# A recurrence in sweeps: the state by halves into the history, TensorE by input half into four banks, the steps written out

## The edit

The history gets one more slot of 256 lanes in front, so that slot 0 holds the start of a sweep and slot t + 1 the state after step t. VectorE writes each new state there, one feature half at a time, with a signal for each half; the separate tiles `state` and `start`, and ScalarE's copy, are gone. TensorE takes the input half q in the outer loop and the output half m in the inner one, waits for each input half, and accumulates into a PSUM bank of its own for each group and output half. ScalarE and GpSimd signal and wait by half. The loop over the 32 steps is written out in the program, in place of a loop on the engines; the loop over sweeps stays. `wg` moves into the tail of the enlarged `xy` tile.

```diff
-        pred = ps("pred", [P, 2, 512])
+        pred = ps("pred", [P, 2, DH, 512])
@@ vector
-                        mine.add(nc.vector.tensor_copy(lanes_of(start, g)[:, m, :, 1:CHUNKS],
-                                                       lanes_of(state, g)[:, m, :, 0:CHUNKS - 1]))
-                mine.wait(vec)
-                for g in range(2):
-                    nc.vector.tensor_copy(state[:, g, :, :], start[:, g, :, :]).then_inc(state_ready[g], 1)
-                with vec.Fori(0, S) as t:
...
-                        vec.wait_ge(free_ready[g], n * S + t + 1)
-
-                        vec.wait_ge(stored[g], n * S + t + 1)
-                        nc.vector.tensor_tensor(state[:, g, :, :], free[:, g, :, :], bent[:, g, :, :],
-                                                ALU.subtract).then_inc(state_ready[g], 1)
+                        mine = slice(g * B // 2, (g + 1) * B // 2)
+                        nc.vector.tensor_copy(chunks(slot(hist, 0), m)[:, mine, 1:CHUNKS],
+                                              chunks(slot(hist, S), m)[:, mine, 0:CHUNKS - 1]).then_inc(state_ready[g], 1)
+                for t in range(S):
+                    for g in range(2):
+                        vec.wait_ge(pred_ready[g], n * S + t + 1)
+                        nc.vector.tensor_tensor(bent[:, g, :, :], pred[:, g, :, 0:GL], lanes(gain, t, g), ALU.mult).then_inc(bent_ready[g], 1)
+                        vec.wait_ge(bent_ready[g], n * S + t + 1)
+                        for m in range(DH):
+                            vec.wait_ge(free_ready[g], n * (DH * S) + DH * t + m + 1)
+                            nc.vector.tensor_tensor(lanes(hist, t + 1, g)[:, m, :], free[:, g, m, :], bent[:, g, m, :],
+                                                    ALU.subtract).then_inc(state_ready[g], 1)
@@ tensor
-                        pe.wait_ge(state_ready[g], n * (S + 1) + t + 1)
-                        for m in range(DH):
-                            for q in range(DH):
-                                ins = nc.tensor.matmul(pred[:, g, m * GL:(m + 1) * GL], k["wr"][:, q, m * P:(m + 1) * P],
-                                                       state[:, g, q, :], start=(q == 0), stop=(q == DH - 1))
+                        for q in range(DH):
+                            pe.wait_ge(state_ready[g], n * STATES + DH * t + q + 1)
+                            for m in range(DH):
+                                ins = nc.tensor.matmul(pred[:, g, m, 0:GL], k["wr"][:, q, m * P:(m + 1) * P],
+                                                       lanes(hist, t, g)[:, q, :], start=(q == 0), stop=(q == DH - 1))
@@ scalar
-                        nc.scalar.copy(at_step(hist, g, t), state[:, g, :, :]).then_inc(stored[g], 1)
+                            act.wait_ge(state_ready[g], n * STATES + DH * t + m + 1)
+                            nc.scalar.activation(kept[:, g, m, :], lanes(hist, t, g)[:, m, :], ACT.Copy,
+                                                 scale=k["keep"][:, m:m + 1]).then_inc(kept_ready[g], 1)
@@ gpsimd
-                        ins.then_inc(free_ready[g], 1)
+                            nc.gpsimd.tensor_tensor(free[:, g, m, :], kept[:, g, m, :], lanes(drive, t, g)[:, m, :],
+                                                    ALU.add).then_inc(free_ready[g], 1)
```

More of the change, by code:

```diff
@@ L116, in normalise_and_gate @@
         xn = sb("xn", [P, 2, 4, D])
-        wg = sb("wg", [P, DH, D])
+        wg = k["wg"]
         xnT_ps = ps("xnT_ps", [P, 2, DH, SPAN])
@@ L241, in _, with slot, chunks @@
             over_spans(pe, body)
-def lanes_of(ap, g):
-    return ap[:, g, :, :].rearrange("p m (b c) -> p m b c", c=CHUNKS)
+def slot(hist, t):
+    return hist[:, :, t * LANES:(t + 1) * LANES]
+def chunks(ap, m):
+    return ap[:, m, :].rearrange("p (b c) -> p b c", c=CHUNKS)
 def always(eng):
@@ L255, in unless, with sweep @@
     return lambda eng: eng.If(eng.value_load(flag[:], min_val=0, max_val=P) != P)
[L258 to L268, removed]
+def sweep(nc, k, name, count, when=always):
+    hist, drive, gain = k["hist"], k["drive"], k["gain"]
+    lanes = lambda a, t, g: a[:, :, t * LANES + g * GL:t * LANES + (g + 1) * GL]
+    S, STATES = STEPS, DH * (STEPS + 1)
     with ExitStack() as ctx:
@@ L275, in sweep @@
         bent = sb("bent", [P, 2, DH, GL])
-        pred = ps("pred", [P, 2, 512])
-        own = sem("own")
+        pred = ps("pred", [P, 2, DH, 512])
         state_ready = [sem(f"state_ready{g}") for g in range(2)]
@@ L281, in sweep @@
         pred_ready = [sem(f"pred_ready{g}") for g in range(2)]
-        stored = [sem(f"stored{g}") for g in range(2)]
+        bent_ready = [sem(f"bent_ready{g}") for g in range(2)]
         block = ctx.enter_context(nc.Block())
-        TURN = 2
         @block.vector
@@ L288, in _ @@
             with when(vec), vec.Fori(0, count) as n:
-                mine = Steps(own, n * (4 + TURN * S))
                 for g in range(2):
                     for m in range(DH):
-                        mine.add(nc.vector.tensor_copy(lanes_of(start, g)[:, m, :, 1:CHUNKS],
-                                                       lanes_of(state, g)[:, m, :, 0:CHUNKS - 1]))
-                mine.wait(vec)
-                for g in range(2):
-                    nc.vector.tensor_copy(state[:, g, :, :], start[:, g, :, :]).then_inc(state_ready[g], 1)
@@ L298, in _ @@
-                with vec.Fori(0, S) as t:
-                    turn = Steps(own, n * (4 + TURN * S) + 4 + t * TURN)
+                        mine = slice(g * B // 2, (g + 1) * B // 2)
+                        nc.vector.tensor_copy(chunks(slot(hist, 0), m)[:, mine, 1:CHUNKS],
+                                              chunks(slot(hist, S), m)[:, mine, 0:CHUNKS - 1]).then_inc(state_ready[g], 1)
+                for t in range(S):
                     for g in range(2):
                         vec.wait_ge(pred_ready[g], n * S + t + 1)
-                        turn.add(nc.vector.tensor_tensor(bent[:, g, :, :], pred[:, g, 0:DH * GL].rearrange("p (m c) -> p m c", m=DH),
-                                                         at_step(gain, g, t), ALU.mult))
-                        turn.wait(vec)
-                        vec.wait_ge(free_ready[g], n * S + t + 1)
-                        vec.wait_ge(stored[g], n * S + t + 1)
-                        nc.vector.tensor_tensor(state[:, g, :, :], free[:, g, :, :], bent[:, g, :, :],
-                                                ALU.subtract).then_inc(state_ready[g], 1)
+                        nc.vector.tensor_tensor(bent[:, g, :, :], pred[:, g, :, 0:GL], lanes(gain, t, g), ALU.mult).then_inc(bent_ready[g], 1)
[4 more added lines that the diff above has]
+                                                    ALU.subtract).then_inc(state_ready[g], 1)
@@ L312, in _ @@
                 for g in range(2):
-                    vec.wait_ge(state_ready[g], (n + 1) * (S + 1))
-                    vec.wait_ge(stored[g], (n + 1) * S + 1)
+                    vec.wait_ge(state_ready[g], (n + 1) * STATES)
         @block.tensor
@@ L318, in _ @@
             with when(pe), pe.Fori(0, count) as n:
-                with pe.Fori(0, S) as t:
+                for t in range(S):
                     for g in range(2):
-                        pe.wait_ge(state_ready[g], n * (S + 1) + t + 1)
-                        for m in range(DH):
-                            for q in range(DH):
-                                ins = nc.tensor.matmul(pred[:, g, m * GL:(m + 1) * GL], k["wr"][:, q, m * P:(m + 1) * P],
-                                                       state[:, g, q, :], start=(q == 0), stop=(q == DH - 1))
+                        for q in range(DH):
[3 more added lines that the diff above has]
+                                                       lanes(hist, t, g)[:, q, :], start=(q == 0), stop=(q == DH - 1))
                         ins.then_inc(pred_ready[g], 1)
@@ L330, in _ @@
         def _(act):
[L331 to L337, removed]
             with when(act), act.Fori(0, count) as n:
[L339 to L342, removed]
+                for t in range(S):
                     for g in range(2):
-                        act.wait_ge(state_ready[g], n * (S + 1) + t + 2)
-                        keep_state(g)
-                        nc.scalar.copy(at_step(hist, g, t), state[:, g, :, :]).then_inc(stored[g], 1)
+                        for m in range(DH):
+                            act.wait_ge(state_ready[g], n * STATES + DH * t + m + 1)
+                            nc.scalar.activation(kept[:, g, m, :], lanes(hist, t, g)[:, m, :], ACT.Copy,
+                                                 scale=k["keep"][:, m:m + 1]).then_inc(kept_ready[g], 1)
         @block.gpsimd
@@ L351, in _ @@
             with when(pool), pool.Fori(0, count) as n:
-                with pool.Fori(0, S) as t:
+                for t in range(S):
                     for g in range(2):
                         for m in range(DH):
```

(38 more changed lines are left out.)

## The computation

```python
x = layernorm(x0)                                  # (4, 2048, 256)
keep = sigmoid(decay); away = 1 - keep
z = sigmoid(x @ Wg.T + bg)
def step(h, inp):                                  # over the 2048 positions
    x_t, z_t = inp
    error = x_t - (h @ Wr.T + br)
    h_new = keep * h + away * (z_t * error)
    return h_new, h_new
y = layernorm(scan(step, zeros)) * ln_w + ln_b
x = x0 + y @ Wo.T + bo
x = x + attention(layernorm(x)) + top-2-of-8 experts(layernorm(x))
```

## Baseline

| what | value |
|---|---|
| median of three runs | 2987.49 us |
| the profiled execution's own time, and its span | 2995.34 us, 2994.0 us |
| first and last start of the recurrence's matmuls (L325) | 115.1 us, 430.0 us |
| granted TensorE clock, mean of the execution | 0.967 |
| busy in 225 to 300 us: PE, PEld | 64.64, 58.94 us of 75 |
| busy in 225 to 300 us: DVE, ACT, POOL | 53.45, 58.36, 57.52 us of 75 |

### Profiler output for the unedited kernel

The page is one execution under the profiler, slowest core; times in us unless marked ns, Lnnn a source line. Parts: engine busy times, 40 slices in busy tenths (PEclk is TensorE's granted clock), DMA queues, the critical chain, the costliest instruction groups (busy, mean ns, idle before and its releaser), DMA issues. The chain is left out here.

```text
span 2994.0 us, 50156 instructions
## 1 busy us (share of the span) xinstructions
PE 2737.8 (91%) x17696; PEld 1272.4 (42%) x17696; DVE 1169.3 (39%) x2469; ACT 2341.7 (78%) x3176; POOL 325.2 (11%) x564
## 2 busy tenths in 40 slices
PE   5888878679999999799999987999999979999999
PEld 2577767533333334333333344333333343333333
DVE  7877778632222224422222235222222252222222
ACT  2577773369998996589999965989999749998998
POOL 0377764200000001000000010000000000000000
PEclk9999999789999999899999998999999989999999
DMA  3000004660403003703040028040400171304000
GB/s 117 4 0 0 0 32 153 206 121 1 54 10 60 1 15 108 159 1 54 1 69 1 15 73 184 10 55 1 68 1 8 57 191 26 54 1 54 1 8 22
DMA packets 78298, 149.55 MB, mean 50 GB/s; under 512 B 9817, under 2 KB 39769, under 8 KB 73369
## 3 DMA queue, kind: packets, MB, share of 16 engines
q1 hardware_dynamic: 78104, 146.96, 22.1%
HBM read 95.35 MB, written 51.45 MB: 49 GB/s over the span
## 5 line engine op out<-in xcount | busy, mean ns | idle before, releaser
L1111 ACT ACTIVATE att_probs<-att_s_ps 128x1024 f32<-128x1024 f32 x2048 | 1931.9, 1030 | 276.3 <-PE att_s_ps L1051 276.3
L1062 PE MATMUL att_pv_ps<-att_probs,values 128*17 128x512 f32 x8192 | 983.7, 598 | 2.1 <-DVE att_mixed L1126 2.1
L1146 DVE TENSOR_TENSOR att_biased<-att_x_ps,att_bpair 128x512 f32<-128x512 f32 x256 | 177.1, 692 | 1515.4 <-PE att_x_ps L1086 1515.4
L1051 PE MATMUL att_s_ps<-qst,kst 50*128 50x512 f32 x4096 | 757.4, 447 | 1.1 <-ACT att_probs L1111 1.1
L1051 PEld LDWEIGHTS att_s_ps<-qst,kst 50*128 50x128 f32 x4096 | 309.4, 186 | 626.1 <-ACT att_probs L1111 602.5
L1086 PE MATMUL att_x_ps<-att_wp,xt 128*128 128x512 f32 x1536 | 499.5, 433 | 13.1 <-DVE att_wp L1122 13.1
L1062 PEld LDWEIGHTS att_pv_ps<-att_probs,values 128*17 128x17 f32 x8192 | 188.1, 97 | 501.5 <-issue 334.1
L1086 PEld LDWEIGHTS att_x_ps<-att_wp,xt 128*128 128x128 f32 x1536 | 250.2, 189 | 224.1 <-issue 185.4
L325 PE MATMUL sweep_pred<-state,wr 128*128 128x128 f32 x2048 | 272.6, 288 | 50.2 <-DVE state L310 31.5
L325 PEld LDWEIGHTS sweep_pred<-state,wr 128*128 128x128 f32 x2048 | 248.8, 198 | 74.7 <-DVE state L310 54.6
L357 POOL TENSOR_TENSOR sweep_free<-sweep_kept,drive 128x128 f32<-128x128 f32 x512 | 248.8, 513 | 181.5 <-ACT sweep_kept L333 180.4
(11 more groups left out here) (139 smaller groups left out, 1080.2 us busy)
## 6 DMA issues: line engine op xcount, KB each, us to landing
pieces<-pr_piece SPq DMA_DIRECT2D x64, 512.0 KB, 3.2
qst<-pieces SPq DMA_DIRECT2D x72, 256.0 KB
kst<-pieces SPq DMA_DIRECT2D x72, 256.0 KB
xy<-in_x SPq DMA_DIRECT2D x16, 512.0 KB, 7.4
proj_x<-in_x SPq DMA_DIRECT2D x16, 512.0 KB, 4.1
x<-proj_x SPq DMA_DIRECT2D x16, 512.0 KB, 2.9
acc<-x SPq DMA_DIRECT2D x16, 512.0 KB, 5.4
att_wpair<-in_wexp SPq DMA_DIRECT2D x16, 512.0 KB, 24.7
```

The source lines that it names most:

```text
L1051: ins = nc.tensor.matmul(s_ps[:, u % BANKS, h, :], kst[rows, g % 2, pair, kt * P:(kt + 1) * P], qst[rows, g % 2, pair, it * SPAN:(it + 1) ...
L1062: ins = nc.tensor.matmul(pv_ps[32 * h:32 * h + VC, :], values[:, kt, g * GH + h, :], probs[:, (2 * key + h // 2) % SLOTS_OF_PROBS, h % 2, ...
L1111: nc.scalar.activation(probs[:, u % SLOTS_OF_PROBS, :, :], s_ps[:, u % BANKS, :, :], ACT.Exp, scale=HD ** -0.5).then_inc(exp_done, 1)
L1146: nc.vector.tensor_tensor(biased[:], x_ps[:], bpair[:, g % 2, :], ALU.add).then_inc(x_taken, 1)
```

## Measured

The kernel needs nearly the same time, 0.35% more.

After the change the kernel took 2999.99 us (median of six runs, 2998.6 to 3004.04); the kernel before, in the same comparison, took 2989.24 us (median of six, 2987.4 to 2994.25). The ratio is 1.0035, with a 95% interval of 1.0023 to 1.0048: slower by 0.35%, about 10.7 us, where some 31 us faster had been forecast. The profiled execution of after took 3001.7 us and has a span of 3000.4 us.

What follows compares the result with a forecast made beforehand. No engine was full; the first group's own loop set the pace. Saving 0.21 us times 128, 27 us, plus about 1 us for each of four sweeps took 31 us off 2987.5: 2957 us, range 2936 to 2982.

Steps and rivals of the forecast that it cites:

- a step of 2.17 us: Recurrence of 128 steps: likeliest step length after the change, within 2.10 to 2.25 us, 0.21 us less than before.
- the loop to 2.10 us: First group's loop in the recurrence: TensorE starts once half the state is written, 0.17 us earlier, from 2.27 us.
- The estimate of 0.29 us: VectorE's half subtraction: length estimated from instructions of 512 columns (692 ns) and 256 columns (0.42 us).
- VectorE's six instructions: VectorE's load per step of the recurrence, a rival bound close to the loop: near 2.0 to 2.1 us.
- the unfavourable case: Split subtractions contend with GpSimd, VectorE fills 2.5 us a step, kernel about 3000 us; slower by over 0.2%: 0.09.
- the average step before: Recurrence before the change: some 2.38 us a step over the stage; 0.21 us less, times 128, gives 27 us.
- each gap between sweeps: Between sweeps: VectorE's 1.62 us wait for the last copy and one round of copies go, about 1 us per sweep.

## Afterwards

### Why the prediction was wrong

It forecast 2957 us and a step of 2.17 us; 2999.99 us and 2.33 us were measured, on the other side of the kernel before, which took 2989.24 us.

**The cause.** Splitting the subtraction did shorten the loop from TensorE back to TensorE, but it made VectorE the limit, because the two short subtractions run into GpSimd's additions. Each reads both of its operands from SBUF, as GpSimd's additions do. Alone the pair took 0.49 us, beside GpSimd 0.75 us, and with two groups the step became 2.33 us where the kernel before had 2.28 us in three of its four sweeps. With nothing changed but the place of one operand, the product with the gain, which went from SBUF to PSUM, where TensorE's result lies as well, the pair took 0.48 us also beside GpSimd, the step 2.10 us and the kernel 2971.83 us, a ratio of 0.9927 to the kernel before, where the changed kernel has 1.0035. That is 28 us below the changed kernel by the medians, 27 us between the spans of the two profiled executions (3000.4 and 2973.2 us), and the steps of the four sweeps took 263.1 us in place of 293.0: the whole of the missing gain in the steps.

So the contention took the gain away. That the kernel came out slower than before, and not level with it, lies mostly in two jumps that the written-out code made longer, told below: 6.3 us in the profiled executions.

The Trainium skill, "SBUF — State Buffer", section "SBUF: two separate sides", says that VectorE and GpSimd share a pair of ports under an exclusive lock, which a VectorE instruction with two SBUF inputs takes against a GpSimd instruction that reads SBUF, and that the one that comes second fully blocks. The traces agree: the second subtraction of the pair, started 0.06 us behind a GpSimd addition, took 0.54 us in place of 0.29 and ended 0.14 us after that addition; and with one subtraction of 256 columns per group it was GpSimd's additions that grew, to 547 ns on average, from 454 ns with the product in PSUM.

**Step by step.**

- That the first half of the state, written 0.29 us after the subtraction's start, would let TensorE start earlier and bring the loop to 2.10 us: right, once one operand lay in PSUM; TensorE then began 0.05 us after the first half was written. That the step is 2.10 us to the hundredth is luck: from TensorE's start to the product it was 1.20 us and not 1.30, and from the product to the subtraction 0.56 us and not 0.46. The estimate of 0.29 us was right, for a subtraction by itself.
- That VectorE's six instructions would need 2.0 to 2.1 us: this is the term that failed. It is what undisturbed lengths make, two of 0.42 and four of 0.29 us; the pair took 0.75 us and not about 0.5, and the six with their small pauses 2.33 us. The trace of before had the sign of it, a subtraction of 0.66 us in place of 0.43 while GpSimd was adding, and the prediction used it only for the unfavourable case.
- That case, that the split subtractions contend with GpSimd and the kernel takes about 3000 us, is the one that came, with a chance of 0.09. Its mechanism is the one the runs showed; its 3000 us is luck, since its step was put at 2.5 us, and 2.33 us and the losses at two jumps made the same time.
- That the average step before was 2.38 us, of which 0.21 us would go 128 times, 27 us: near for the profiled execution, whose steps, the longer first ones included, took 291.8 us in four sweeps, 2.35 us each. With the product in PSUM they took 263.1 us, 28.7 us less. That this kernel is 20 us below the one before and not 31 is for the greater part the two terms that follow. But 2.38 us is no step's length: one sweep ran at 2.44 us and three at 2.28 us.
- That each gap between sweeps would shrink by about 1 us, as nothing waits for the last copy any more: wrong. The copy's wait went, but VectorE sat 3.0 to 3.3 us before the next sweep's first instruction, and the three gaps grew by 0.8 us each on average (22.8 against 20.4 us together). With one subtraction per group, hence a shorter VectorE program, it sat 0.6 us and the gaps were 4.0 us; with the product in PSUM, which leaves the length as it is, it sat 3.0 to 3.1 us.
- Not in the sum at all: the skipped second use of the sweep, written out too, made the way from the verdict to the projection 4.0 us longer (6.17 against 2.19 us). With the steps in a loop it was 2.17 us again.

The account of the loss, first between the two profiled executions, whose spans differ by 6.4 us (3000.4 and 2994.0): the steps of the four sweeps took 1.2 us more (293.0 against 291.8), the three gaps 2.3 us, the skipped code 4.0 us, together 7.5 us; the first matmul 0.4 us earlier (114.65 against 115.07 us) and a shorter look at the defect (6.05 us from the last subtraction to the verdict against 7.27) give 1.6 us back. That leaves 5.9 us. The medians differ by 10.7 us. If the kernel before ran all four sweeps at its faster rate (71.95 us, against 73.26 us on average after), the steps make 5.2 us in place of 1.2 and the account 9.9 us. That it did so in most timed runs is argued from this and not shown; its runs spread over 13 us (2985.57 to 2998.95).

On the two jumps the Trainium skill, "Runtime: NRT & Kernel Launch", section "Instruction fetch mechanics", says that a taken branch to a target outside what the sequencer holds must fetch it first. The pauses that came and went with the length of the program, 3.31 against 0.62 us and 6.17 against 2.17 us, agree with that; that the fetching of instructions is what fills them is argued, and no run here shows where the border lies. The same section prefers full unrolling to control flow at run time, and the steps of the changed kernel were faster written out, 2.33 against 2.74 us, though the loop of the kernel before ran at 2.28 us.

### What to carry to other kernels

When VectorE and GpSimd work in the same microsecond, price a VectorE instruction with two SBUF operands by its length beside GpSimd, not by its length alone, and look first whether one operand can live in PSUM: here that one line was worth 28 us. Splitting an instruction to release a consumer earlier pays only if the engine that runs the pieces has the time; add up its step with the pieces before counting the earlier start. In this kernel the written-out code was dear to jump over (4.0 us) and, on VectorE, to jump back in (3.0 to 3.3 us against 0.6), so count these jumps before writing a loop out, and keep the part that is usually skipped short.

### What the runs showed of the hardware that was not expected

- A VectorE instruction held up by GpSimd shows as a longer instruction and not as idle time in front of it: 0.54 us in place of 0.29.
- VectorE's return to the start of a sweep cost 0.55 to 0.62 us of idle time with one subtraction per group and 3.01 to 3.31 us with two, and 0.57 us with two when the steps were in a loop; jumping over the unused written-out sweep cost 4 us.
- The pause between sweeps cost twice. After 3.7 to 4.9 us without a matmul, in the kernels before, after and with the product in PSUM, TensorE's granted clock was 0.50 behind each of the nine gaps, and the first step took up to 3.42 us; with one subtraction per group, after 1.9 us, it kept 1.00 behind all three, and the first step took 2.49 us. With the steps in a loop, after 2.4 to 2.6 us, it fell behind two of six gaps.
- The kernel before ran the same sweep at 2.44 or at 2.28 us a step in one execution; with the second group's subtraction at 0.58 to 0.69 us in the slower one, beside GpSimd, the same contention is the likely reason, which no run here isolates.
